# Cross-attention and an fp4 feed-forward layer on one core: all four engines' orders changed, and the last three fp4 grids computed differently

### What is the reference?

```python
# B=32, S=128, UNITS=128, NUM_HEADS=16, dh=8; called with memory=ctx_2048, query=_layernorm(x)
k_mem, v_mem = jnp.split(memory, 2, axis=2)
logits = jnp.einsum('bhqd,bhkd->bhqk', Q, Kh) + b          # Q scaled by dh ** -0.5
logits = logits + MASK_VALUE * (1.0 - valid)[:, None, None, :]
out = jnp.einsum('bhqk,bhkd->bhqd', jax.nn.softmax(logits, axis=-1), Vh)

def fp4_quant_dequant(x):                                   # blocks of 16 along the last dim
    scale = jnp.maximum(jnp.max(jnp.abs(xb), axis=-1, keepdims=True) / 6.0, 1e-12)
    xn = xb / scale
    q = _GRID[jnp.searchsorted(_MID, jnp.abs(xn))] * jnp.sign(xn) * scale

x = x + xattn(ctx_2048, _layernorm(x), b, seq_len)
h = silu(fp4_linear(_layernorm(x), w_gate)) * fp4_linear(_layernorm(x), w_up)     # 128 -> 352
x = x + fp4_linear(h, w_down)                                                      # 352 -> 128
```

### What does the change do?

- Each engine gets a new list: the same operations in another sequence and, for many, with another offset to the step. The loop runs from step -6 to B + 7 instead of -4 to B + 5.
- For grids 31, 32 and 33 both products run on VectorE instead of GpSimd.
- Grids 32 and 33 work on the 352 columns of h alone; their transposes and the copy leave out the first 128 columns.
- TensorE's waits ahead of the transposes into `rows_ps` are worded anew.

The diff, cut to its core:

```diff
-        FIRST_STEP, LAST_STEP = -4, B + 5
+        FIRST_STEP, LAST_STEP = -6, B + 7
...
+        TAIL = B - 1
+
+        def cols(n):
+
+            return slice(0, G) if n < B else slice(U, G)
+
+        def cols_q(n):
+
+            return slice(0, G // QB) if n < B else slice(U // QB, G // QB)
...
# GpSimd
-                if in_grid(n):
+                if 0 <= n < TAIL:
 
                     wait(pool, grid_vec[G_GRID], n + 1)
                     wait(pool, gq_turned, n)
...
# ScalarE
+                    nc.scalar.activation(g_abs[:, cols(n)], g_scaled[:, cols(n)], ACT.Abs, scale=ROUND_FACTOR).then_inc(grid_abs, 1)
...
+                    c = 0 if here(n) else 1
+                    copy(gq_t[:, c:, :].rearrange("p c s -> p (c s)"), gq_ps[:, c * P:GP]).then_inc(gq_kept, 1)
...
# VectorE
+            def grid_last(n):
+
+                at, q = cols(n), cols_q(n)
+                wait(dve, grid_vec[G_GRID], n + 1)
+                wait(dve, gq_turned, n)
+                nc.vector.tensor_tensor(blocks(gq[:, at]), blocks(g_grid[:, at]), each_block(g_scale[:, q]), ALU.mult).then_inc(gq_pool, 1)
...
                 if in_grid(n):
                     grid(n, G_GRID)
+                if TAIL <= n < B + H_LAG:
+                    grid_last(n)
...
                     grid(n, G_INV)
+                if TAIL <= n < B + H_LAG:
+                    grid(n, G_SCALED)
...
# TensorE
+                n = t - 6
+                if here(n):
+
+                    wait(pe, gq_kept, n + H_LAG + 1)
+                    wait(pe, out_vec, n)
+                    wait(pe, ffn_vec[F_H], upto(n + 2))
...
-                    for c in range(1 + IC):
+                    for c in range(0 if here(n) else 1, 1 + IC):
                         last = nc.tensor.transpose(gq_ps[:, c * P:(c + 1) * P], gq[:, c * P:(c + 1) * P], ident_f[:, :])
...
+                    if n < 4 or n > B - 5:
+                        wait(pe, q_kept, upto(n + 2))
+                        wait(pe, qm_kept, upto(n))
                     turn(q_split[:, n % 3], qm_turned)
```

More of the change, by code:

```diff
@@ L321, in step @@
                 if here(n):
[L323 to L336, removed]
                     wait(pool, k_high, n + 1)
@@ L350, in step @@
                          kv_all[:, n, U:2 * U].rearrange("p (i e c d) -> p i e c d", i=PC, e=2, c=CH)).then_inc(v_laid, 1)
[L351 to L355, removed]
+                n = t - 2
+                if 0 <= n < TAIL:
+                    wait(pool, grid_vec[G_INV], n + 1)
+                    wait(pool, grid_vec[G_SHIFTED], n)
+                    nc.gpsimd.tensor_tensor(blocks(g_scaled[:, :]), blocks(g_in[:, :]), each_block(g_inv[:, :]), ALU.mult).then_inc(grid_vec[G_SCALED], 1)
                 n = t - 1
@@ L360, in step @@
                     nc.gpsimd.tensor_tensor(x_all[:, n, :], o_norm[:, :], x_all[:, n, :], ALU.add).then_inc(res_vec[O_RES], 1)
+                n = t + 3
+                if here(n):
+                    wait(pool, q_act, n + 1)
+                    wait(pool, qm_turned, n - 2)
+                    copy(q_split[:, n % 3, :, 0:2, :], times(heads(q_f[:, n % 2, :]), 2)).then_inc(q_prep[Q_H], 1)
+                n = t + 3
+                if here(n):
+                    wait(pool, q_prep[Q_H], n + 1)
+                    nc.gpsimd.tensor_tensor(q_split[:, n % 3, :, 2, :], heads(q_f[:, n % 2, :]), q_split[:, n % 3, :, 0, :].bitcast(F32),
+                                            ALU.subtract).then_inc(q_prep[Q_L], 1)
                 n = t + 4
@@ L381, in step @@
                                             ALU.mult).then_inc(slope_pool, 1)
+                n = t + 4
+                if in_norms(n):
                     wait(pool, slope_pool, n + 1)
@@ L397, in step @@
             def step(t):
-                n = t - 1
+                n = t - 2
+                if in_grid(n):
+                    wait(act, grid_vec[G_SCALED], n + 1)
+                    wait(act, grid_vec[G_GRID], n)
+                    nc.scalar.activation(g_abs[:, cols(n)], g_scaled[:, cols(n)], ACT.Abs, scale=ROUND_FACTOR).then_inc(grid_abs, 1)
+                n = t - 3
+                if here(n):
+                    wait(act, gate_done, n + 1)
+                    wait(act, ffn_vec[F_GATE], n)
+                    nc.scalar.activation(th[:, :], gate_ps[:, 0:I], ACT.Tanh, scale=0.5).then_inc(tanh_done, 1)
+                n = t
                 if here(n):
@@ L493, in step @@
                     copy(k_split[:, n % 2, :, 3, 0:2], bm_parts[:, n, :].bitcast(F32).unsqueeze(1).broadcast_to((P, H, 2))).then_inc(k_bias, 1)
+                n = t
+                if here(n):
+                    wait(act, pv_done, n + 1)
+                    wait(act, o_turned, n)
+                    copy(o_cols[:, :], o_ps[:, 0, :]).then_inc(o_kept, 1)
+                n = t + 3
+                if here(n):
+                    wait(act, q_turned, n + 1)
+                    wait(act, scores_done[1], n - 1)
+                    copy(q_rows[:, n % 2], rows_ps[:, :, :]).then_inc(q_kept, 1)
@@ new lines, in step @@
+                n = t + 4
+                if here(n):
+                    wait(act, shift_pool, n + 1)
+                    wait(act, q_prep[Q_L], n - 1)
+                    nc.scalar.activation(q_f[:, n % 2, :], x_all[:, n, :], ACT.Identity, bias=ln_shift[:, LN1:LN1 + 1],
+                                         scale=ln_slope[:, 0, LN1:LN1 + 1]).then_inc(q_act, 1)
+                n = t - 2
+                if n == 0:
+                    act.wait_ge(w_turned, 2)
+                    copy(w_gate_t[:, :], gate_ps[:, 0:IP]).then_inc(w_kept, 1)
+                    copy(w_up_t[:, :], up_ps[:, 0:IP]).then_inc(w_kept, 1)
+                    act.wait_ge(w_turned, 3)
+                    copy(w_down_t[:, :, :].rearrange("p c n -> p (c n)"), gate_ps[:, 0:IP]).then_inc(w_kept, 1)
@@ new lines, in step @@
+                if in_grid(n):
+                    wait(act, gq_turned, n + 1)
+                    wait(act, up_done, upto(n))
+                    wait(act, down_done, upto(n - H_LAG))
+                    c = 0 if here(n) else 1
+                    copy(gq_t[:, c:, :].rearrange("p c s -> p (c s)"), gq_ps[:, c * P:GP]).then_inc(gq_kept, 1)
+                n = t + 1
+                if here(n):
+                    wait(act, st_done[0], n + 1)
+                    wait(act, pv_done, n - 1)
+                    nc.scalar.activation(probs[:, n % 2, 0], st_ps[:, :, :, :].rearrange("p e i q -> p (e i) q"), ACT.Exp).then_inc(exp_done[0], 1)
@@ L495, in _ @@
+                n = t + 3
+                if here(n):
+                    wait(act, k_turned, n + 1)
+                    wait(act, st_done[1], n - 2)
+                    copy(k_rows[:, n % 3], rows_ps[:, :, :]).then_inc(k_kept, 1)
+                if n == 2:
+                    act.wait_ge(w_vec[G_SCALED], 1)
+                    nc.scalar.activation(w_abs[:, :], w_scaled[:, :], ACT.Abs, scale=ROUND_FACTOR).then_inc(w_abs_done, 1)
             run_steps(act, step)
@@ L574, in step @@
             def step(t):
[L575 to L608, removed]
-                n = t + 1
-                if here(n):
-                    wait(dve, scores_done[1], n + 1)
-                    nc.vector.tensor_reduce(neg_max[:, HC:H], scores, AX_X, ALU.max, negate=True).then_inc(max_vec[MAX1], 1)
-                n = t - 1
-                if here(n):
-                    wait(dve, o_turned, n + 1)
-                    wait(dve, res_vec[O_NORM], n)
-                    nc.vector.reciprocal(o_inv[:, :].rearrange("p (m c) -> p m c", c=CH), o_heads[:, :, :, DH]).then_inc(res_vec[O_SUM], 1)
-                n = t + 1
-                if here(n):
-                    wait(dve, max_vec[MAX1], n + 1)
-                    nc.vector.tensor_copy(part(n % 3, 0), nm).then_inc(max_vec[NM_H], 1)
                 n = t - 1
@@ L634, in step @@
                 if here(n):
+                    wait(dve, scores_done[1], n + 1)
+                    wait(dve, max_vec[NM_L], n)
+                    nc.vector.tensor_reduce(neg_max[:, HC:H], scores, AX_X, ALU.max, negate=True).then_inc(max_vec[MAX1], 1)
+                n = t - 1
+                if here(n):
+                    wait(dve, res_vec[O_RES], n + 1)
+                    wait(dve, res_vec[LN2_AGGR], n)
+                    nc.vector.bn_stats(ln2_stats[:, :], x_all[:, n, :]).then_inc(res_vec[LN2_STATS], 1)
@@ new lines, in step @@
+                n = t + 1
+                if here(n):
+                    wait(dve, max_vec[MAX1], n + 1)
+                    nc.vector.tensor_copy(part(n % 3, 0), nm).then_inc(max_vec[NM_H], 1)
+                n = t - 1
+                if here(n):
+                    wait(dve, res_vec[LN2_STATS], n + 1)
+                    wait(dve, shift_pool, n + LN_LAG)
+                    nc.vector.bn_aggr(ln_mv[:, LN2, :], ln2_stats[:, :]).then_inc(res_vec[LN2_AGGR], 1)
+                n = t + 1
@@ L647, in step @@
-                n = t - 6
```

(182 more changed lines are left out.)

83 lines of the change are left out of this document (16 added, 67 removed).

### Where does the old version spend its time?

The page is one execution under the profiler, slowest core; times in us unless marked ns, Lnnn a source line. Parts: engine busy times, 40 slices in busy tenths (PEclk is TensorE's granted clock), DMA queues, the critical chain, the costliest instruction groups (busy, mean ns, idle before and its releaser), DMA issues. The chain is left out here.

```text
span 286.6 us, 9314 instructions
## 1 busy us (share of the span) xinstructions
PE 249.5 (87%) x3291; PEld 194.5 (68%) x3291; DVE 241.6 (84%) x608; ACT 218.0 (76%) x426; POOL 193.4 (67%) x400
## 2 busy tenths in 40 slices
PE   0699786889999999999999999999999999876985
PEld 0598674667777776777777777777777777655775
DVE  5454577999999999999999999999999999867551
ACT  2415678999999998999999999999999998773230
POOL 5613556777777777777777777777777776665331
PEclk9999999999999999999999999999999999999799
DMA  4996000000000000000000000000000000000000
GB/s 123 317 327 192 2 3 1 2 2 0 3 22 3 18 2 22 2 19 2 22 3 18 2 23 2 21 1 22 3 21 0 21 3 22 0 22 0 22 18 21
DMA packets 11582, 9.55 MB, mean 33 GB/s; under 512 B 720, under 2 KB 10768, under 8 KB 11536
## 3 DMA queue, kind: packets, MB, share of 16 engines
q1 hardware_dynamic: 11536, 8.95, 10.5%
HBM read 6.85 MB, written 2.10 MB: 31 GB/s over the span
## 5 line engine op out<-in xcount | busy, mean ns | idle before, releaser
L709 PEld LDWEIGHTS s_ps<-k_rows,q_rows 26*128 26x128 f32 x512 | 34.5, 190 | 24.0 <-ACT k_rows L391 15.6
L699 PE MATMUL rows_ps<-ident_f,q_split 128*128 128x128 f32 x256 | 41.0, 284 | 8.6 <-POOL q_split L327 8.6
L368 POOL TENSOR_TENSOR ln_var<-ln_mv,eps 128x2 f32<-128x2 f32 x37 | 17.3, 468 | 43.4 <-DVE ln_mv L677 36.0
L709 PE MATMUL s_ps<-k_rows,q_rows 26*128 26x128 f32 x512 | 43.5, 288 | 3.1 <-DVE neg_max L580 1.5
L580 DVE TENSOR_REDUCE neg_max<-s_ps 128x8 f32<-128x1024 f32 x32 | 39.0, 1219 | 7.7 <-PE s_ps L709 7.7
L403 ACT ACTIVATE probs<-st_ps 128x1024 f32<-128x1024 f32 x32 | 32.7, 1023 | 13.8 <-PE st_ps L713 13.8
L713 PE MATMUL st_ps<-qm_rows,k_rows 28*128 28x128 f32 x512 | 42.4, 283 | 0.0
L334 POOL TENSOR_TENSOR g_scaled<-g_in,g_inv 128x480 f32<-128x480 f32 x34 | 34.1, 1004 | 11.3 <-DVE g_inv L545 9.4
L613 DVE TENSOR_REDUCE neg_max<-s_ps 128x8 f32<-128x1024 f32 x32 | 37.3, 1167 | 4.2 <-PE s_ps L709 4.2
L438 ACT ACTIVATE probs<-st_ps 128x1024 f32<-128x1024 f32 x32 | 32.8, 1026 | 9.0 <-PE st_ps L713 9.0
L832 PE MATMUL gate_ps<-w_gate_t,gq_t 128*128 128x352 f32 x64 | 27.7, 514 | 13.6 <-ACT gq_t L391 13.6
(11 more groups left out here) (94 smaller groups left out, 593.7 us busy)
## 6 DMA issues: line engine op xcount, KB each, us to landing
kv_all<-in_ctx_dram SPq DMA_DIRECT2D x1, 3072.0 KB, 21.0
out_dram<-x_all SPq DMA_DIRECT2D x16, 128.0 KB, 1.8
kv_all<-in_ctx_dram SPq DMA_DIRECT2D x1, 768.0 KB, 7.2
x_all<-in_x_dram SPq DMA_DIRECT2D x1, 384.0 KB, 5.3
kv_all<-in_ctx_dram SPq DMA_DIRECT2D x1, 256.0 KB, 3.6
w_raw<-in_L_ffn_w_down_dram SPq DMA_DIRECT2D x1, 176.0 KB, 4.1
x_all<-in_x_dram SPq DMA_DIRECT2D x1, 128.0 KB, 2.2
w_raw<-in_L_ffn_w_gate_dram SPq DMA_DIRECT2D x1, 128.0 KB, 3.3
```

What stands on the lines that cost most here:

```text
L699: last = nc.tensor.transpose(rows_ps[:, i, :], src[:, 4 * i:4 * i + 4].rearrange("p h s d -> p (h s d)").bitcast(F32), ident_f[:, :])
L709: last_s = nc.tensor.matmul(s_ps[:, e, i, :], q_rows[at, n % 2, i, :], k_rows[at, n % 3, i, :], start=True, stop=True)
```

### What were the times without the change?

| | kernel before |
|---|---|
| median of three runs | 290.3 us |
| the profiled execution, its own time | 288.42 us |
| its span | 286.6 us |
| TensorE busy | 249.5 us (87%) |
| VectorE busy | 241.6 us (84%) |
| ScalarE busy | 218.0 us (76%) |
| GpSimd busy | 193.4 us (67%) |
| mean granted TensorE clock | 0.994 |

### Faster or slower?

New time over old: 0.942, so faster.

The kernel after the change takes 271.18 us (median of 4 runs, 270.52 to 273.1) against 289.34 us before (median of 4, 286.28 to 292.41): a ratio of 0.942, with a 95% interval from 0.931 to 0.952. The ratio is between the means of the fast runs, 288.3 and 271.5 us: the run of 292.41 us belongs to a slower state and is left out. So the change gains about 17 us. The span of its profile is 270.0 us against 286.6.

What follows compares the result with a forecast made beforehand. The prediction took VectorE to bound the kernel between 64 and 250 us. From 290.3 us it took 4.5 for the rows, 3.8 for the last stretch and 0 for the fill, giving 282.0 us, range 275.5 to 289.0.

Steps and rivals of the forecast that it cites:

- the sign: Whole kernel: faster by over 2% with chance 0.62, within 2% with 0.28, slower with 0.10.
- a mechanism: VectorE: an operation needing the one just ahead starts late; independent operations between such pairs close gaps, 0.15 us a row.
- the middle term: VectorE's repeated batch rows: closing gaps saves 0.15 us a row (0.05 to 0.25), over 30 rows 4.5 us.
- both layer norm pairs: VectorE's rows: counted among the dependent pairs the new order parts, within the 0.15 us a row; no separate size.
- less queueing: Last stretch, between the grid of row 30's h and the last rows' work: about 1 us saved.
- The fill: Start of the kernel: two more steps, mostly empty, so 0 us was put on it.
- The end: Last dependent chain, 20.0 us from the maximum at 263.84 to the last sum: 3.8 us saved.
- the products on VectorE with the 352 columns: Last two grids in series: 0.8 and 1.2 us saved, narrower steps 0.6, narrower transposes and copies 0.2.
- The strongest way to the other side: A cycle through all four engines exceeds VectorE's work by 0.25 us a row; about 294 us; chance of slower 0.10.

### Why was the prediction wrong?

The prediction had the sign and named a mechanism that is right, but 282.0 us (275.5 to 289.0) stands against 271.18. The main cause of the outcome is the shorter row of the long middle stretch: 7.18 us before and 6.74 after, 11.3 of the 16.6 us between the two spans. VectorE sets that row, and in the old order it lost time where an operation read the result of the one just ahead of it. With two such pairs put together again in the new kernel, and nothing else touched, a row went back to 7.14 us and the kernel to 280.04 us.

**The size of the middle term failed: 0.15 us a row was counted, 0.44 was gained.** The prediction took the engine's idle share (3%, 0.22 us a row) as all that could be closed. That share is a union of records, and records of neighbouring operations overlap. Before, one row's 18 VectorE records add up to 8.13 us and fit into 7.18; after, 7.98 us of records fit into 6.74. The gain is 0.18 us of closed idle time and 0.26 us of less union, mostly overlap. A dependent pair costs more than the gap that can be seen: the h product of 0.51 us held the engine for 0.61 us with its reader behind it and for 0.43 us with another operation behind it. That is 0.18 us, of which 0.10 us is visible as idle time; the fp4 maximum gave 0.13 (0.69 to 0.56). The prediction had both numbers, the gap and the 0.08 us of overlap, and did not add them up for each pair.

These two pairs are 0.31 of the 0.44 us. The prediction also counted both layer norm pairs, but those were parted in the old order already (by the output sum and by a rounding step). The other 0.13 us came mostly from small operations, less 0.05 us that a score maximum lost: from start to next start the reciprocal of the softmax sums went from 0.16 to 0.11 us, the first layer norm's statistics from 0.20 to 0.15 and its aggregate from 0.16 to 0.11. No run shows why.

**The stretch between the last rows and the last grids was left out.** From grid 28 to grid 31 the time fell by 2.0 us, from 19.69 to 17.71. The parted pairs are not the cause: with the two pairs put back it still took 17.71 us. A likely part of it, not tested alone, is the second layer norm, for which the fp4 maximum waits in these rows: its aggregate now starts 0.33 us after the statistics (239.26 to 239.59 us), where it took 0.80 (260.32 to 261.12) with a rounding step of the grid in between. The prediction had about 1 us of less queueing, in the stretch behind this one.

**The fill was put at 0, as its added steps are mostly empty; that step failed too.** Grid 0 started 7.05 us earlier. It comes with the new lists: in the five traces that have them grid 0 starts at 33.9 to 34.7 us, in the three with the old ones at 41.7 to 41.9. Between 21 and 43 us VectorE was busy for 16.6 us instead of 13.2, and GpSimd for 16.3 instead of 10.6, so the first rows' work ran further ahead. In the profiled run 4.85 us of it were given back up to grid 3, 1.0 of them by the order itself and 3.85 with the clock. There TensorE's granted clock was at 0.50 (1.2 GHz) from 45 to 55 us, and grid 3 came at 62.07 us. In the kernel without trailing dummies, the same program up to there, the clock stayed at 1.00 and grid 3 came at 57.85. The second of these took 23.5 us from grid 0 to grid 3, the first 27.4, the kernel before 22.5. So the fill is worth 2.2 us with that dip and 6.4 without.

**The end was forecast at 3.8 us, and that 3.9 were measured up to the last sum is luck: about 2.4 of them are the change's.** The rest is a fall of TensorE's clock in the trace before:

```profile
265.00:272.00 7.00, 6.52 (x55) 5.10 (x51) 3.76 (x10) 2.18 (x4) 2.01 (x3) 0.76 0.08 22
...
270.11 0.52 DVE L588 SCALAR_TENSOR_TENSOR g_in<-gated,up_ps 128x352 f32<-128x352 f32 x1 [1.50 <-PE up_ps L767]
270.67 0.65 DVE L538 TENSOR_REDUCE g_inv<-g_in 128x30 f32<-128x480 f32 x1
```

The clock was at 0.50 there from 267 to 269 us, after five microseconds (260 to 265) in which TensorE was busy for 3.3. The six down matmuls took 1.39 us instead of 0.89, the h product waited 1.50 us for them, and grid 32's maximum started 6.83 us after grid 31's. With the old lists and only the two moves of VectorE, which change nothing this late in the kernel, the same step ran at full clock and took 5.37 us:

```profile
291.18 0.65 DVE L538 TENSOR_REDUCE g_inv<-g_in 128x30 f32<-128x480 f32 x1 [0.96 <-ACT g_in L418]
...
296.55 0.65 DVE L538 TENSOR_REDUCE g_inv<-g_in 128x30 f32<-128x480 f32 x1
```

An estimate from these two traces for the old stretch at full clock is 19.99 - 1.46 = 18.53 us. The new order with both products still on GpSimd and all 480 columns took 18.20, the whole change 16.09. So the order gave 0.3 us, where about 1 was forecast, and the products on VectorE with the 352 columns gave 2.1, where 2.8 were: a product took 0.66 and 0.53 us there, not 0.6 and 0.45.

The end of the program went the other way. The change lets the step loop run two steps longer, and TensorE's dummy matmuls run in each of these steps: 96 of them behind the last down matmuls, where 32 stood before. They end at 269.73 us, 5.0 us after the last sum. Without them the end came 3.0 us sooner. So from grid 31's maximum to the end the two traces differ by 1.1 us only, less than the 1.46 us of the clock.

**The strongest way to the other side did not happen, but it was real.** The prediction feared a new cycle through several engines, longer than VectorE's work. The new lists have none: VectorE is busy for 49.74 of 50 us. The old lists with the pairs parted do have it: 8.13 us a row, where the h product waited 0.99 us for TensorE's down matmuls and the second layer norm's statistics 0.19 us for GpSimd, and 7.63 us with these moved to the head of the step, where the wait had gone over to ScalarE's order. Which of the other engines' moves are needed to avoid all such waits is open.

The Trainium skill, "VectorE: DVE Perf Modes", in the section "The DRAIN you can't avoid", reports a chain of copies that took the same time with a semaphore after each as with one after the last, and says the semaphore costs nothing extra. That is about signalling. What cost time here is another case: every VectorE operation of a row signals in both kernels, and the time to the next start grew by 0.18 us for the h product and by 0.13 us for the fp4 maximum where the next operation waits on the one just ahead, in the traces of four kernels.

### What carries over to other kernels?

On an engine that sets the pace, lay out the starts of one period and give each operation the time to the next start; compare the same operation with a reader and with a stranger behind it. The two readers that followed directly cost 0.18 and 0.13 us here, and the idle share showed only part of it. Parting such a pair moves an operation across its partners on other engines, so look first at what it waits for: one swap hid or exposed a 1 us wait. When a loop of steps is made longer, look at what the extra steps still issue at the very end. Before two traces are compared stretch by stretch, look at the granted clock in each stretch: a dip in the trace before passed for 1.46 us of gain here.

### What did the runs show that was not expected?

- A small VectorE operation was stretched when it met GpSimd. In the trace before, the cast of 16 columns that starts at 146.03 us is 0.38 us long and ends at 146.41; GpSimd's two-input difference, which started at 145.92, ends at 146.38. In the new kernel the cast is 0.16 us, and the 16-column difference two places on, at 146.45, takes 0.35 us and ends at 146.80; GpSimd's difference, started at 146.30, ends at 146.76. With the pairs put back the cast was at 0.45 us and ended at 144.24, 0.05 after a GpSimd difference. By the Trainium skill, "GPSIMD Engine Reference", in the section "1. Specifications", GpSimd shares its SBUF interfaces with VectorE and contends with VectorE's two-port modes and its operations with two SBUF inputs; the 16-column difference has two such inputs and agrees with it; whether the cast runs in a two-port mode no run here shows. No run isolates the contention, and it costs about the same, 0.17 to 0.18 us a row, in both kernels.
- The granted clock in the fill differed between runs of identical code. Behind nearly the same holes (1.31 and 0.67 us in one trace, 1.32 and 0.67 in the other) it fell to 0.50 for 10 us in one profile and stayed at 1.00 in another; grid 3 came 4.2 us later, more than the second part of the change is worth. The mean clock of a run does not tell its time by itself: the changed kernel took 270.52 us at 0.981 and 270.59 at 0.994.
